# Second product of the experts of a routed layer, tiles 8 to 38: one f32 product becomes three bf16 products

### What is the reference?

```python
x = x + attn_a(layernorm(x))
x = x + ffn(layernorm(x), W1, W2, Wr)
x = x + attn_b(layernorm(x))
x = x + ffn(layernorm(x), W1, W2, Wr)

def ffn(x, W1, W2, Wr):              # E, DFF, TOPK = 8, 512, 2 and D = 128
    probs = softmax(einsum('btd,ed->bte', x, Wr))
    topk_vals, topk_idx = top_k(probs, TOPK)
    gate = topk_vals / topk_vals.sum(-1) placed at topk_idx
    h = silu(einsum('btd,efd->btef', x, W1))
    y = einsum('btef,edf->bted', h, W2)
    return einsum('bte,bted->btd', gate, y)
```

### What was edited?

From tile 8 on the second product is made of three bf16 products in place of one f32 product: high half of h times high half of W2, high times low, low times high. The high half of W2 is read in place, as the upper 16 bits of each f32 word; the low half is written once by GpSimd, one subtraction per expert, in the attention stage, into space shared with tensors that are no longer needed (`HLS`). After the silu, ScalarE writes the high half of h as packed bf16 (`HFH`), and VectorE the low half (`HFL`, `hidden_lo`). From the results of tile 4 to 7 on, the scaling by the gate (`y_out`) moves from ScalarE to VectorE. The product of the low half of h comes last in a tile, behind a wait of its own.

```diff
@@ -60,6 +60,7 @@
 NPH = len(PHASES)
 NY = 4
 RUN, NRUN = 4, 16
+SPLIT_FROM = 8
 GROUPS = [list(range(g, min(g + 4, NTILE))) for g in range(0, NTILE, 4)]
 NGRP = len(GROUPS)
 YGROUPS = [list(range(g, g + 4)) for g in range(0, NTILE - 7, 4)] \
@@ -220,8 +221,9 @@
         XN, XZ, HZ = (sb(n, [P, TB, D]) for n in ("XN", "XZ", "HZ"))
         XT = sb("XT", [P, 2, SP_])
         QF = sb("QF", [P, 2, SP_])
-        HL = sb("HL", [P, 2, 2, SP_], BF16)
-        SELB = sb("SELB", [P, 2, 2, NG, P], BF16)
+        HLS = sb("HLS", [P, NE * DFF // 2 + 2 * 2 * SP_], BF16)
+        SELB = HLS[:, 0:NE * DFF // 2].rearrange("p (m i g r) -> p m i g r", m=2, i=2, g=NG)
+        HL = HLS[:, NE * DFF // 2:].rearrange("p (m i s) -> p m i s", m=2, i=2)
         QK = sb("QK", [P, 2, 2, NG, SPAN], BF16)
         QKM = sb("QKM", [P, 2, 2, 4, NG, SPAN], BF16)
         VBF = sb("VB", [P, NU * NPAIR * 2 * 2 * VW])
@@ -278,6 +280,15 @@
         YS = [w2r[:, 1536 + 512 * i:1536 + 512 * i + 512].rearrange("p (t d) -> p t d", d=D) for i in range(NY)]
 
 
+        W2H = WB[:].rearrange("p e k d -> p (e k d)").bitcast(BF16) \
+            .rearrange("p (e k d h) -> p e k d h", e=NE, k=KF, h=2)[:, :, :, :, 1]
+        W2L = HLS[:, 0:NE * DFF].rearrange("p (e k d) -> p e k d", e=NE, k=KF)
+        hfh = QF[:].rearrange("p i s -> p (i s)")[:, 0:3 * DFF // 2].bitcast(BF16)
+        HFH = [hfh[:, DFF * i:DFF * i + DFF].rearrange("p (k s) -> p k s", k=KF) for i in range(3)]
+        hfl = XT[:].rearrange("p i s -> p (i s)")[:, 0:3 * DFF // 2].bitcast(BF16)
+        HFL = [hfl[:, DFF * i:DFF * i + DFF].rearrange("p (k s) -> p k s", k=KF) for i in range(3)]
+
+
         XR = [XZ[:]] * B, [x[:, 0:2].rearrange("p j k d -> p (j k) d") for x in YL]
 
         XBT, QB, KB, OT = (H1[:, i, :] for i in range(4))
@@ -315,6 +326,10 @@
             for i, (c, _, _) in enumerate(PHASES[:upto]):
                 n = c - (PHASES[i - 1][0] if i else 0)
                 eng.wait_ge(s[f"f_sent{i}"], 16 * TOP_K * TB * n * (f + 1))
+
+        def hl_made(f, t):
+
+            return f * (NTILE - SPLIT_FROM) + t - SPLIT_FROM + 1
 
         def x_got(f, g):
 
@@ -482,8 +497,19 @@
                 biased(XN[:], 0, "a_biased")
                 biased(X[:, TB * b:TB * b + TB, :], 1, "a_biased")
 
+            def second_weights_lo(e):
+
+                nc.gpsimd.tensor_tensor(W2L[:, e], WB[:, e], W2H[:, e], ALU.subtract).then_inc(s["w2_lo"], 1)
+
             def beside(c, t):
 
+                if c == 1 and t == 1:
+                    pool.wait_ge(s["ld_w2"], 16)
+                    pool.wait_ge(s["a_sel_ps"], 10)
+                if c == B - 1 and t == 1:
+                    pool.wait_ge(s["a_sent"], 16 * 2 * PIECES * (B - 1))
+                if c in (1, B - 1) and 1 <= t <= NE // 2:
+                    second_weights_lo(NE // 2 * (c > 1) + t - 1)
                 if t == 0 and c + 1 < B:
                     rstd(1, "a", 2 * (c + 1) + 2, o=TB * (c + 1))
                 if t == 0 and c >= 1:
@@ -836,8 +862,22 @@
                         pe.wait_ge(s["f_ys"], h * NTILE + YGROUPS[before][-1] + 1)
                     i = t - YGROUPS[y][0]
                     o = PS[:, 4 + m % 2, i * D:i * D + D]
+                    if t < SPLIT_FROM:
+                        for k in range(KF):
+                            last = mm(o, HF[n % 3][:, k, :], WB[:, e, k, :].rearrange("p o c -> p (o c)"), start=k == 0,
+                                      stop=k == KF - 1)
+                        last.then_inc(s["f_y"], 1)
+                        return
+                    if f == 0 and t == SPLIT_FROM:
+                        pe.wait_ge(s["w2_lo"], NE)
+                    pe.wait_ge(s["f_hh"], hl_made(f, t))
                     for k in range(KF):
-                        last = mm(o, HF[n % 3][:, k, :], WB[:, e, k, :].rearrange("p o c -> p (o c)"), start=k == 0,
+                        for w in (W2H, W2L):
+                            mm(o, HFH[n % 3][:, k, :], w[:, e, k, :].rearrange("p o c -> p (o c)"),
+                               start=k == 0 and w is W2H, stop=False)
+                    pe.wait_ge(s["f_hl"], hl_made(f, t))
+                    for k in range(KF):
+                        last = mm(o, HFL[n % 3][:, k, :], W2H[:, e, k, :].rearrange("p o c -> p (o c)"), start=False,
                                   stop=k == KF - 1)
                     last.then_inc(s["f_y"], 1)
 
@@ -1233,16 +1273,16 @@
                 tanh(0)
                 for t in range(NTILE):
                     silu(t)
+                    if t >= SPLIT_FROM:
+                        act.wait_ge(s["f_hf"], f * NTILE + t + 1)
+                        fn(HFH[(f * NTILE + t) % 3], HF[(f * NTILE + t) % 3], ACT.Copy).then_inc(s["f_hh"], 1)
                     if t % 4 == 2 and t // 4 + 1 < NGRP:
                         tanh(t // 4 + 1)
                     if t == ROUTED[f][0]:
                         route_x_t(f, B - 1)
                     for y, tiles in enumerate(YGROUPS):
-                        if tiles[-1] == t - 2:
+                        if tiles[-1] == t - 2 and t < SPLIT_FROM:
                             y_out(y)
-                for y, tiles in enumerate(YGROUPS):
-                    if tiles[-1] > NTILE - 3:
-                        y_out(y)
 
             def b_x_t(b):
                 act.wait_ge(s["b_xt_ps"], b + 1)
@@ -1661,6 +1701,24 @@
                 def turned(g):
                     rows_turned(f, g)
 
+                def y_out(y):
+
+                    m = f * len(YGROUPS) + y
+                    dve.wait_ge(s["f_gate"], f * NGRP + YGROUPS[y][-1] // 4 + 1)
+                    dve.wait_ge(s["f_y"], f * NTILE + YGROUPS[y][-1] + 1)
+                    if m >= NY:
+                        dve.wait_ge(s[f"f_ysent{m % NY}"], 16 * y_sent(m % NY, f, y - NY + 1))
+                    for i, t in enumerate(YGROUPS[y]):
+                        v.tensor_scalar(YS[m % NY][:, i, :], PS[:, 4 + m % 2, i * D:i * D + D], GATE[:, t:t + 1], None,
+                                        ALU.mult).then_inc(s["f_ys"], 1)
+
+                def hidden_lo(t):
+
+                    n = f * NTILE + t
+                    dve.wait_ge(s["f_hh"], hl_made(f, t))
+                    dve.wait_ge(s["f_y"], n - 2)
+                    v.tensor_tensor(HFL[n % 3], HF[n % 3], HFH[n % 3], ALU.subtract).then_inc(s["f_hl"], 1)
+
                 def identities(g):
                     n, ts = f * NGRP + g, slice(GROUPS[g][0], GROUPS[g][-1] + 1)
                     w = len(GROUPS[g])
@@ -1702,9 +1760,21 @@
                     turned(2)
                     identities(2)
                 route_table(f, 2)
-                for g in range(3, NGRP):
-                    turned(g)
-                    identities(g)
+                for t in range(SPLIT_FROM, NTILE):
+                    g = t // 4 + 1
+                    late = 4 * g in [t0 for _, t0, _ in PHASES]
+                    turns = t % 4 == 2 + late and g < NGRP
+                    if turns:
+                        turned(g)
+                    for y, tiles in enumerate(YGROUPS):
+                        if tiles[-1] == t - 2:
+                            y_out(y)
+                    hidden_lo(t)
+                    if turns:
+                        identities(g)
+                for y, tiles in enumerate(YGROUPS):
+                    if tiles[-1] > NTILE - 3:
+                        y_out(y)
 
             def combine(f, c):
 
```

More of the change, by code:

```diff
@@ L292, in program @@
             "bias_all_ps", "bias_all", "a_xn", "a_biased",
-            "wt_hi", "wt_lo",
+            "wt_hi", "wt_lo", "w2_lo", "f_hh", "f_hl",
             "a_steps", "h_var", "h_rstd", "a_xz", "a_xt_ps", "a_xt", "a_qk_ps", "a_qf", "a_hl",
@@ L440, in _ @@
             nc.gpsimd.memset(ONES[:], 1.0).then_inc(s["ones_ready"], 1)
-            nc.gpsimd.memset(SELB[:], 0.0).then_inc(s["sel_zero"], 1)
+            nc.gpsimd.memset(SELB, 0.0).then_inc(s["sel_zero"], 1)
             def rstd(k, name, n, c=TB, o=0):
```

### Where does the old version spend its time?

How to read it: one execution, slowest core, us unless ns; L and a number is a source line. 1 busy time by engine, 2 the same in 40 slices (tenths; PEclk the granted TensorE clock), 3 DMA queues, 4 the chain that set the end, 5 groups by cost and what they waited for, 6 DMA issues and landing times.

```text
span 465.4 us, 15581 instructions
## 1 busy us (share of the span) xinstructions
PE 373.6 (80%) x5778; PEld 326.2 (70%) x5778; DVE 238.6 (51%) x914; ACT 233.2 (50%) x538; POOL 184.4 (40%) x195
## 2 busy tenths in 40 slices
PE   0878799999999795996999980689983899599940
PEld 0457788698689674695999970477773799599840
DVE  5467768569768747485112103556877742121105
ACT  8668675856755471451545440567641335155420
POOL 5400120020042571075775573110275627654660
PEclk9999899999999899797999995599986599899985
DMA  8748698797764111013332115000011221331118
GB/s 278 312 124 299 200 302 272 209 301 219 236 204 173 32 47 45 1 48 77 100 99 65 33 45 167 14 0 1 8 53 50 74 60 60 103 97 45 32 30 270
DMA packets 51641, 55.67 MB, mean 120 GB/s; under 512 B 6347, under 2 KB 40275, under 8 KB 51314
## 3 DMA queue, kind: packets, MB, share of 16 engines
q1 hardware_dynamic: 47026, 46.18, 32.8%
q0 software_dynamic: 4544, 8.50, 5.6%
HBM read 23.29 MB, written 31.10 MB: 117 GB/s over the span
## 4 chain that ended last, share of the span: by engine, by line
PE 61%; DVE 11%; DMA 7%; issue 7%; ACT 5%; POOL 4%; SPq 4%; POOLq 0%; DVEq 0%; ACTq 0%
PE PS L840 14%; PE PS L567 10%; PE PS L671 5%; PE PS L823 4%; PE PS L825 3%; PE PS L824 3%; PE PS L571 3%; PE PS L650 3%; PE PS L656 2%; PE PS L623 2%; PE PS L1011 2%; DMA QKM<-YY 2%; PE PS L797 2%; POOL XS L514 2%; ACT PF L1266 2%
## 5 line engine op out<-in xcount | busy, mean ns | idle before, releaser
L526 POOL DMA_INDIRECT YY<-HYS,ID x78 | 76.7, 983 | 51.2 <-ACT HYS L1228 31.7
L840 PE MATMUL PS<-WB,HYS 128*128 x624 | 90.7, 291 | 0.0
L446 POOL TENSOR_TENSOR SM<-VE,NHALF 128x4 f32<-128x4 f32 x24 | 25.2, 1050 | 157.9 <-DVE VE L1340 145.6
L1211 ACT ACTIVATE HYS<-PS 128x512 f32<-128x512 f32 x78 | 46.8, 600 | 70.1 <-PE PS L825 67.5
L514 POOL DMA_INDIRECT XS<-W1R,SLOT x64 | 63.6, 994 | 41.9 <-DVE SLOT L1510 24.4
L840 PEld LDWEIGHTS PS<-WB,HYS 128*128 128x128 f32 x624 | 78.8, 199 | 1.1
L823 PE MATMUL PS<-QKM,WA 128*128 128x128 bf16 x312 | 61.4, 226 | 2.5 <-DVE QKM L1652 1.8
L825 PE MATMUL PS<-QKM,WA 128*128 128x128 bf16 x312 | 61.7, 227 | 0.0
L824 PE MATMUL PS<-QKM,WA 128*128 128x128 bf16 x312 | 61.1, 225 | 0.0
L1652 DVE COPY QKM<-PS 128x1024 bf16<-128x1024 bf16 (+1 forms) x20 | 13.5, 677 | 92.7 <-PE PS L797 85.4
L1393 DVE TENSOR_REDUCE NM<-PS 128x8 bf16<-128x512 f32 x64 | 41.1, 683 | 20.4 <-PE PS L623 17.1
(11 more groups left out here) (191 smaller groups left out, 702.5 us busy)
## 6 DMA issues: line engine op xcount, KB each, us to landing
XS<-SPARE SPq DMA_DIRECT2D x32, 524.0 KB, 5.8
QKM<-XS SPq DMA_DIRECT2D x78, 65.5 KB
QKM<-YY SPq DMA_DIRECT2D x16, 256.0 KB, 4.5
QK<-HLD SPq DMA_DIRECT2D x12, 288.0 KB, 3.7
QKM<-HLD SPq DMA_DIRECT2D x48, 72.0 KB, 2.9
HLD<-HL SPq DMA_DIRECT2D x24, 136.0 KB, 3.2
W1R<-in_W1t SPq DMA_DIRECT2D x1, 2048.0 KB, 13.0
WB<-in_W2t SPq DMA_DIRECT2D x1, 2048.0 KB, 15.8
```

The source lines that it names most:

```text
L526: pool.indirect_dma_start(out=YY[f], out_offset=to, in_=YS[n % NY][:, i, :], in_offset=None, bounds_check=NPAIRS - 1, oob_is_err=False) \
L840: last = mm(o, HF[n % 3][:, k, :], WB[:, e, k, :].rearrange("p o c -> p (o c)"), start=k == 0, stop=k == KF - 1)
L1211: fn(HF[n % 3], PS[:, n % 3, :].rearrange("p (k s) -> p k s", k=KF), ACT.Silu).then_inc(s["f_hf"], 1)
```

### How fast was the old version?

| | us |
|---|---|
| median of 3 runs (lowest to highest) | 469.39 (469.24 to 471.54) |
| the profiled execution, its own time | 467.24 |
| span of its profile | 465.4 |
| PE busy (share of the span) | 373.6 (80%) |
| VectorE (DVE) busy | 238.6 (51%) |
| ScalarE (ACT) busy | 233.2 (50%) |
| GpSimd (POOL) busy | 184.4 (40%) |
| second product, L840, PE busy | 90.7 |
| chain that ended last: share of L840 | 14% |

### What did the forecast say?

The prediction took TensorE's products to bound the expert loop: 0.27 of 0.32 us kept per tile, over 24 tiles in the first pass and 22 in the second, 46 x 0.27 = 12.4 us saved, giving 457 us, range 451 to 466.

### Did it help?

The kernel now needs 6.9% more time.

The changed kernel takes 501.64 us (median, 500.69 to 506.07) where the kernel before took 469.31 us beside it: 1.069 times as long, 95% interval 1.065 to 1.073, that is 32 us slower. The span of the profile went from 465.4 to 499.5 us, by 34.1 us.

A forecast was written before the change was run, and what follows sets the result against it.

The forecast's parts named there:

- TensorE's products bound the loop, 1.62 us per tile: Expert loop: TensorE's products set the tile time, 0.97 us second product plus 0.65 us first; change brings 1.30 us.
- The second product becomes 0.65 us instead of 0.97: Expert loop, TensorE: twelve bf16 products, about 0.055 us each, replace the f32 second product; 0.32 us less per tile.
- Half-word reads at half pace: TensorE's second product: eight of twelve products take 0.11 us, 1.1 us per tile, about 477 us; slower kernel given 0.08.
- The other engines fit: Expert loop, per group: GpSimd 5.14 us, ScalarE 4.8, VectorE about 3.9 besides old work, under TensorE's 6.1; little room.
- The subtractions on GpSimd cost nothing: Attention stage: eight subtractions, 1.3 us each, fall into GpSimd's idle time; nothing charged.

### Why was the prediction wrong?

- **Main cause.** The experts' weights have addresses that are known only at run time, and TensorE's own queue computes them, 0.12 to 0.13 us for each. By the rows of its register instructions a tile needed 12 before and 16 after the change. The loop went from 1.83 to 2.39 us per tile, and the two expert passes became 29 us longer, of 34 us in the profiled span. So the kernel went from 469.31 to 501.64 us, where I had forecast 457. With nothing but four more addresses per tile the kernel before took 493.34 us instead of 470.22; with the change left whole and the eight addresses of the other, untouched product taken away, the changed kernel took 464.19 us.
- **TensorE's products bound the loop, 1.62 us per tile: the step that failed.** I took a tile's time on TensorE for the sum of its products, and put the address computations between them at nothing. At 0.13 us, twelve addresses come to about 12 x 0.13 = 1.56 us, nearly as much as the products. In most tiles of the kernel before they were hidden beside the long f32 product: 0.97 us of work on four addresses, in which the stream ran ahead. The trace of the kernel before shows how close it was: in about one tile of four the short products already start 0.12 us per new address apart, and the tile takes 1.91 instead of 1.62 us. The change shortened the work that hid the addresses and added four more. A run of the kernel before with fewer addresses wasn't made.
- **The second product becomes 0.65 us instead of 0.97: it took 1.17 us, though each product is as fast as said.** Products without an address of their own start 0.056 us apart in the changed kernel. With a fixed expert in the first product, where most tiles have no products further apart than that, a whole tile takes 1.35 us, against the 1.30 us that I summed, and a group of four takes 6.12 us in the second pass, against my 6.1. With 16 addresses the eight second products with new addresses start 0.12 us apart in most tiles, and the untouched twelve of the first product take 1.09 instead of 0.65 us.
- **Half-word reads at half pace: the risk that I named gave the right side for a reason that doesn't hold.** I had priced a slower kernel, 477 us, by TensorE reading every second half-word of the f32 weights at half pace, with 1.1 us for the second product. That 1.17 us was measured is a coincidence: the four products that read those half-words without a new address run at 0.056 us each, as the products with packed operands do in the run with a fixed expert. The risk that came true was none that I had named.
- **The other engines fit: right.** ScalarE's copy took 0.63 us (0.60 said), VectorE's subtraction 0.69 us (0.68 said), the scaled results 0.29 us (0.30 said). TensorE waited for neither engine from 245 to 300 us nor from 415 to 470 us. When the eight addresses of the first product were gone, GpSimd's sends of 1.29 us followed each other almost without a gap in the first pass, close behind as forecast. Taking the last eight addresses away too gave 462.42 us, no gain that could be told apart from the 464.19 us with eight.
- **The subtractions on GpSimd cost nothing: wrong by 4 us.** I had asked only whether GpSimd had the time. The eight subtractions, added alone to the kernel before, cost 3.9 us (474.09 against 470.22): VectorE's normalisations beside them went from 1.12 to 4.02 us for four, as long as the four subtractions beside them (4.03 us), and VectorE lies on the path there. What holds it up stands in no row.
- **The sum.** Four addresses alone make 23.1 us and the subtractions alone 3.9 us, 27.0 of the 32.3 us if they add. Most of the other 5 us lies in the passes: from first to last send they take 73.4 and 83.5 us in the changed kernel, and 71.8 and 81.4 us in the kernel before with four more addresses per tile, 1.6 and 2.1 us less. Which part of the change makes this, the eight more products per tile or something else, no run shows.

### What carries over to other kernels?

Count the register instructions of an engine's queue (PEldq here) beside its products: where addresses depend on data, each new one cost TensorE's stream 0.12 to 0.13 us here, and it stayed hidden in most tiles of the kernel before (12 addresses, 1.62 us of products) and of the run with eight left (1.35 us of products). Products that start evenly apart, further than their own pace (0.12 us here against 0.056 us), with no other engine in the waits, are the sign to look for. Before long products are replaced by more short ones, sum up the stream as well as the products, and make the loop so that one address serves several products. Work given to an idle engine must also be checked against what runs beside it, not only against that engine's idle time.

### What did the runs show of the hardware?

- An address computed in registers on TensorE's queue (one register instruction of mostly 32 to 46 ns): 0.13 us each, from 12 to 16 per tile with the same number and size of products (1.83 to 2.34 us per tile). Where the addresses are not computed ahead, products with a new address each start 0.12 to 0.13 us apart; products without one start 0.056 us apart.
- A bf16 product of 128 columns whose moving operand is every second half-word of f32 words: 0.056 us from start to start, as with packed operands (the run with a fixed expert in the first product).
- Four normalisations of 128x128 f32 on VectorE beside four of GpSimd's 128x512 subtractions (f32 in, bf16 out; 4.03 us): 4.02 us instead of 1.12 us.
